# A graph network on one core: the end of layer 1 and the node stage of layer 2 as one stage in chunks

## The chip, the cores and the metric

One core of a Trainium2 chip runs the kernel. The time is device time in microseconds, the median of several executions. Engines: TensorE (PE), VectorE (DVE), ScalarE (ACT), GpSimd (POOL), and SyncE (SP), which here only issues transfers.

## What is computed

Four graph layers on 6250 nodes of 256 features and 100000 edges sorted by destination. Each layer adds to x what it makes of h, the normalized x:

```python
h = relu(layernorm(x)); x = x + segment_sum(edge_weight * (h @ W0)[dst], src) + b0
h = relu(layernorm(x)); x = x + relu(segment_sum(gate * edge_weight1 * (h @ W1[type])[src], dst))
h = relu(layernorm(x)); x = x + gat_softmax_over_all_edges(h) + b2
h = relu(layernorm(x)); x = x + relu(gat_softmax_per_node(h) + b3)
```

Layer 2 (the third) has 4 heads of 64. Its node part makes g = h @ W2 (256 columns) and from it two scores a head, `sum(leaky_relu(g, 0.2) * a_src)` and `sum(leaky_relu(g, 0.2) * a_dst)`. The edge part then takes g and the source scores by edge, and weighs.

## The kernel before

Nodes are held in 49 tiles of 128 (NT = 49, the last one partly filled). `t["x"]` is all of x in SBUF, 128 partitions x 49 x 256; `t["agg"]` holds the sum over the edges, 49 x 272. `program` runs the stages one behind the other; every stage is a block with a barrier of all engines at its end: `prepare`, `nodes` 0, `sorted_edges`, `nodes` 1, `relation_edges`, `nodes` 2, `attention_edges` 2, `middle`, `attention_edges` 3, `finish_local`.

`relation_edges` is layer 1's edge stage. GpSimd gathers rows of msg_table, TensorE adds them up by one-hot matrices, VectorE adds the sums to agg (L1167). Its last step on VectorE updates all of x in one instruction (L1178): x = max(agg, 0) + x over 12544 elements a partition.

`nodes(nc, t, ins, 2)` is layer 2's node stage. VectorE makes the statistics of all 49 tiles in a loop (L539), then mean, variance, and, behind ScalarE's square root (L490), rstd and shift for all tiles (L542 to L550). After that the tiles go through the engines in a software pipeline:

- ScalarE: norm(i) writes h = Relu(rstd * x + shift) into one of two buffers (L497); copy(i-1) takes the transposed tile out of PSUM into hT (L503); take(i-2) takes the product out of PSUM into `row` (L527). `row` has two buffers, and take waits until the store of the tile two before has landed. The order in ScalarE's queue is norm, copy, take.
- TensorE: turn(i), two transposes (L607), then multiply(i-1), two products into one of two banks (L616).
- VectorE, finish(i), each step waiting for the one before: the slope, `max(0.2 * g, g)` (L583); times the two attention vectors, 512 elements (L585); the sums by head (L586); three copies of the scores, each head twice (L590 to L592).
- SyncE stores the row of 264 columns to `head_table` (L449).
- GpSimd adds the bias of layer 2 to x after norm(i) has read it (L472).

The loops over tiles are hardware loops of two tiles except on GpSimd. `attention_edges` gathers from `head_table` (L1291) and begins behind the barrier (L1282).

`nodes` 0 has the same pipeline with the hT copies on VectorE (L560) and GpSimd's bias add (L482), and `nodes` 1 has multiplies out of PSUM on VectorE (L569). `middle`, between layer 2's edges and layer 3's, is already written in chunks of 7 tiles: an update of x by chunk (L1763 and next), statistics, the small operations for the variance (L1772 to L1776), ScalarE's root, then rstd and shift (L1778, L1779), with an operation of GpSimd on 1792 elements beside it. L1326 is ScalarE's Relu of 1024 elements in the edge stages.

## Time and profile before

| | us |
|---|---|
| median of 3 runs (5918.51 to 5928.38) | 5922.31 |
| the profiled execution, its own time | 5924.24 |
| its span | 5922.5 |
| layer 1's edge stage, last add to agg ends | 3379.4 |
| update of all x on VectorE | 13.2 |
| from the update's start to VectorE's first operation on a tile | 39.4 |
| 49 tiles in the pipeline | 136.7 |
| to the first instruction of the edge stage | 2.8 |

Over the whole span TensorE is busy 74%, VectorE 68%, GpSimd 57% and ScalarE 42%. These are means over stages of different kinds; the change lies in a part of 179 us that begins at 3379.4 us. There VectorE is busy 78% of the first 39.4 us and 90% of the tile loop.

### The profile page before, as it was taken

What the parts mean: (1) busy time and instruction counts of PE and PEld (TensorE: products, weight loads), DVE (VectorE), ACT (ScalarE), POOL (GpSimd) and SP (SyncE); (2) the same over time, 40 slices, a digit from 0 to 9 for tenths busy, and PEclk for the clock granted to TensorE, in tenths of its full rate; (3) what the DMA queues carried; (4) which work ended last, traced back from release to release, by engine and by line L of the source; (5) the groups of instructions that cost most, each with busy time, mean ns of one, the idle gap of its engine ahead of it and who ended that gap; (6) DMA issues with size and microseconds to landing.
All of it is one profiled execution on the core that took longest, in us unless ns stands there. A gap on an engine that the chain in (4) does not pass through costs nothing. (4 is left out here: it accounts for less than half of the span.)

```text
span 5922.5 us, 78091 instructions
## 1 busy us (share of the span) xinstructions
PE 4370.1 (74%) x14421; PEld 2705.8 (46%) x14421; DVE 4002.2 (68%) x13205; ACT 2500.4 (42%) x7545; POOL 3350.2 (57%) x3541
## 2 busy tenths in 40 slices
PE   0567888888799998888788664666666557777774
PEld 0335666666444443333333243444444345555553
DVE  0534666676622223666666687888888879999998
ACT  0334676777622221000000044555555466767663
POOL 2277676676000001777777527777777367777772
PEclk9788999999999998666655577777788777777876
DMA  8666777778644444333333313444444345555553
GB/s 258 214 197 190 227 241 225 236 247 256 173 142 151 146 142 138 106 106 105 105 105 105 89 43 108 113 112 112 112 113 112 92 144 162 160 163 161 158 162 111
DMA packets 561542, 894.49 MB, mean 151 GB/s; under 512 B 74871, under 2 KB 426125, under 8 KB 561032
## 3 DMA queue, kind: packets, MB, share of 16 engines
q0 software_dynamic: 160864, 447.24, 25.3%
q1 hardware_dynamic: 371128, 412.98, 23.0%
q10 hardware_dynamic: 29120, 29.82, 1.6%
q14 instruction: 317, 2.60, 0.1%
q8 instruction: 113, 1.85, 0.1%
HBM read 595.34 MB, written 300.29 MB: 151 GB/s over the span
## 5 line engine op out<-in xcount | busy, mean ns | idle before, releaser
L1291 POOL DMA_INDIRECT a_rows<-head_table,a_index x1664 | 1591.6, 956 | 527.8 <-issue 386.5
L1127 POOL DMA_INDIRECT e_rows<-msg_table,e_index x832 | 788.6, 948 | 1129.1 <-DVE e_index L1138 895.9
L1615 PE MATMUL a_psum<-a_rows,a_S 128*128 128x272 f32 (+1 forms) x3328 | 1208.6, 523 | 69.8 <-DVE agg L1510 68.7
L1091 POOL DMA_INDIRECT sorted<-e_sent,e_index x832 | 807.6, 971 | 387.8 <-issue 197.9
L1190 PE MATMUL e_psum<-e_rows,e_S 128*128 128x256 f32 x1664 | 867.4, 636 | 189.2 <-DMA e_rows<-msg_table,e_index 110.6
L1615 PEld LDWEIGHTS a_psum<-a_rows,a_S 128*128 128x128 f32 x3328 | 815.4, 262 | 287.8 <-DVE agg L1510 119.0
L1510 DVE TENSOR_TENSOR agg<-agg,a_psum 128x128 f32 (+2 forms) x3328 | 811.8, 284 | 81.7 <-PE a_psum L1615 63.7
L1190 PEld LDWEIGHTS e_psum<-e_rows,e_S 128*128 128x128 f32 x1664 | 385.9, 284 | 670.9 <-DMA e_rows<-msg_table,e_index 285.4
L627 PE MATMUL n_pm<-agg,n_hT 128*128 128x512 f32 x1568 | 686.4, 596 | 0.0
L922 DVE TENSOR_TENSOR x<-x,e_pred 128x256 f32 x1072 | 450.5, 420 | 298.3 <-PE e_pred L1041 141.4
L1041 PE MATMUL e_pred<-e_back,e_S 128*128 128x256 f32 x2144 | 565.0, 401 | 59.3 <-DVE x L922 45.5
L1167 DVE TENSOR_TENSOR agg<-agg,e_psum 128x128 f32 x1664 | 380.9, 283 | 277.2 <-PE e_psum L1190 269.7
L490 ACT ACT_TABLE_LOAD x2 | 2.6, 1283 | 1280.2 <-DVE n_var L547 1280.2
L1031 PE MATMUL e_pmsg<-agg,e_ST 128*128 x1664 | 468.2, 416 | 83.1 <-ACT e_sent L781 83.0
L1320 ACT ACTIVATE a_S<-col_no,a_stage 128x128 f32<-128x128 f32 x1664 | 508.0, 388 | 0.0
L1041 PEld LDWEIGHTS e_pred<-e_back,e_S 128*128 128x128 f32 x2144 | 404.2, 198 | 192.8 <-issue 91.6
L781 ACT ACTIVATE e_sent<-e_pmsg,edges 128x256 f32<-128x256 f32 x832 | 343.9, 467 | 327.6 <-PE e_pmsg L1031 327.1
L1489 DVE TENSOR_TENSOR a_rows<-a_rows,a_bank_top 128x2048 f32<-128x2048 f32 x208 | 471.9, 2269 | 0.0
L569 DVE TENSOR_TENSOR n_msg<-n_pm,n_gate 128x512 f32<-128x512 f32 x196 | 135.5, 692 | 491.9 <-PE n_pm L627 491.9
L627 PEld LDWEIGHTS n_pm<-agg,n_hT 128*128 128x128 f32 x1568 | 294.7, 191 | 352.4 <-issue 352.4
L1598 PE MATMUL a_bank_join<-ident,a_join_up 1*72 1x1 f32 x208 | 35.8, 172 | 539.8 <-DVE a_join_down L1414 539.8
L1031 PEld LDWEIGHTS e_pmsg<-agg,e_ST 128*128 128x128 f32 x1664 | 333.7, 207 | 151.8 <-issue 110.1
(272 smaller groups left out, 5738.3 us busy)
## 6 DMA issues: line engine op xcount, KB each, us to landing
e_back<-sorted SPq DMA_DIRECT2D x268, 520.0 KB, 4.8
msg_table<-n_msg SPq DMA_DIRECT2D x49, 2048.0 KB, 7.5
a_loc_row<-loc_step SPq DMA_DIRECT2D x104, 512.0 KB
sorted<-zero ACTq DMA_DIRECT2D x28, 1040.0 KB
sorted<-zero SPq DMA_DIRECT2D x28, 1040.0 KB
e_loc_row<-loc_half SPq DMA_DIRECT2D x104, 256.0 KB
a_rows<-head_table,a_index POOLq DMA_INDIRECT x1664
sorted<-e_sent,e_index POOLq DMA_INDIRECT x832
```

The source lines that it names most:

```text
L627: last = nc.tensor.matmul(pm[slot][:, :], hT[:, par, c, :], w[:, c, p * 2 * F:(p + 1) * 2 * F], start=c == 0, stop=c == 1)
L922: nc.vector.tensor_tensor(row, row, p_red[k // 2][:, k % 2 * F:(k % 2 + 1) * F], ALU.add).then_inc(s["added"], 1)
L1031: last = nc.tensor.matmul(p_msg[i % 2][:, g % 2 * F:(g % 2 + 1) * F], ST[:, n % STR, g % 4 * P:(g % 4 + 1) * P], t["agg"][:, bass.ds(tile[ ...
L1041: last = nc.tensor.matmul(p_red[k // 2][:, k % 2 * F:(k % 2 + 1) * F], S[:, q % SR, k, :], back[:, q % BACK, k, 0:F], start=True, stop=True)
L1091: nc.gpsimd.indirect_dma_start(table(g)[:, :], bass.IndirectOffsetOnAxis(ap=index[:, b % 4, k:k + 1], axis=0), sent[:, b % 2, k, :], None) ...
L1127: nc.gpsimd.indirect_dma_start(rows[:, u, g, :], None, t["msg_table"][:, :], bass.IndirectOffsetOnAxis(ap=index[:, u, g:g + 1], axis=0)).t ...
L1190: last = nc.tensor.matmul(p_sum[g // 2][:, g % 2, :], S[:, u % 2, g, :], rows[:, u, g, :], start=True, stop=True)
L1291: nc.gpsimd.indirect_dma_start(rows[:, u, g, 0:F + H], None, t["head_table"][:, :], bass.IndirectOffsetOnAxis(ap=index[:, u, g:g + 1], axi ...
L1320: last = nc.scalar.activation(S[:, u, g, :], t["col_no"][:, :], ACT.Abs, bias=stage[:, u, g, LOC:LOC + 1], scale=-1.0)
L1489: nc.vector.tensor_tensor(feats, feats, weight, ALU.mult).then_inc(s["weighed"], 1)
L1510: nc.vector.tensor_tensor(here[:, cols], here[:, cols], p_sum[g % 4][:, cols], ALU.add).then_inc(s["added"], 1)
L1615: nc.tensor.matmul(p_sum[g % 4][:, 0:WL], S[:, u, g, :], rows[:, u, g, 0:WL], start=True, stop=True).then_inc(s["sum_done"], 1)
```

## The change

`nodes(nc, t, ins, 2)` is replaced by a new stage `score_nodes`, and the update of x at the end of `relation_edges` is moved into it.

- The work goes in chunks of 7 tiles (TC). VectorE updates x for chunk 0 in one instruction. For the other chunks ScalarE replaces agg by Relu(agg), a chunk at a time (`cut`), and GpSimd adds agg to x by tiles (`update`), 14 tiles ahead of its bias add.
- The statistics of tile i + 12 are made in the loop at tile i (AHEAD = 12), variance and scales of chunk c + 1 at tiles 7c + 1 and 7c + 2. ScalarE's root for chunk c + 1 (`deviation`) stands in its queue behind take(7c + 1).
- max(0.2g, g) is written as 0.2g + 0.8 max(g, 0). The linear part goes through the matrix product: eight columns are appended to the weights, W times the attention vectors summed by head, times 0.2, so TensorE's product has 264 columns. `weigh` makes max(g, 0) * 0.8 att straight out of PSUM in one instruction of 512 elements, `add_up` sums by head, and `score` adds the eight columns of PSUM to the sums with three small instructions, which also write the copies.
- Four PSUM banks for the product (two before), four row buffers (two before). A bank is free again when the scores of its tile are made.
- All loops over tiles are unrolled.

```diff
@@ -1175,8 +1175,6 @@
                 dve.wait_ge(zeroed, 2)
                 batches(dve, batch, U)
                 dve.wait_ge(added, NBAT * G * 2)
-                nc.vector.scalar_tensor_tensor(t["x"][:, :, :], t["agg"][:, :, 0:F], 0.0, t["x"][:, :, :], ALU.max, ALU.add).then_inc(zeroed, 1)
-                dve.wait_ge(zeroed, 3)
             @block.tensor
             def _(pe):
...
+def score_nodes(nc, t, ins):
+    TC, HEADS, RR = 7, 4, 4
+    NC, REP, D = NT // TC, H // HEADS, F // HEADS
+    WS = F + 2 * HEADS
+    AHEAD = 12
...
+        with nc.Block() as block:
+            @block.sync
+            def _(sp):
+                sp.dma_start(w[:, :, 0:F], ins["L2_gnn_W"].rearrange("(c p) o -> p c o", p=P)).then_inc(s["w_in"], 16)
+                a = ins["L2_gnn_att"]
+                for k in range(2):
+                    sp.dma_start(att[:, k, :].rearrange("p (h d) -> p h d", h=HEADS),
+                                 a[0, :, k * D:(k + 1) * D].partition_broadcast(P)).then_inc(s["att_in"], 16)
+                sp.dma_start(bias[:, :], ins["L2_gnn_b"].partition_broadcast(P)).then_inc(s["bias_in"], 16)
+                for i in range(NT):
+                    sp.wait_ge(s["scored"], 3 * i + 1)
+                    sp.dma_start(head_rows[:, i, :], row[:, i % RR, :]).then_inc(stored[i % RR], 16)
+                for k in range(RR):
+                    sp.wait_ge(stored[k], 16 * ((NT - k + RR - 1) // RR))
+            @block.gpsimd
+            def _(pool):
+                def update(i):
+                    pool.wait_ge(s["cut"], i // TC)
+                    nc.gpsimd.tensor_tensor(t["x"][:, i, :], t["x"][:, i, :], t["agg"][:, i, 0:F], ALU.add).then_inc(s["updated"], 1)
+                for i in range(TC, AHEAD + 2):
+                    update(i)
+                pool.wait_ge(s["bias_in"], 16)
+                for i in range(NT):
+                    if i + AHEAD + 2 < NT:
+                        update(i + AHEAD + 2)
+                    pool.wait_ge(normed[i % 2], i // 2 + 1)
+                    last = nc.gpsimd.tensor_tensor(t["x"][:, i, :], t["x"][:, i, :], bias[:, :], ALU.add)
+                last.then_inc(s["biased"], 1)
+                pool.wait_ge(s["biased"], 1)
+            @block.vector
+            def _(dve):
+                link = Chain(dve, s["chain"])
+                def bn(i):
+                    if i >= TC:
+                        dve.wait_ge(s["updated"], i - TC + 1)
+                    nc.vector.bn_stats(stats[:, i, :], t["x"][:, i, :]).then_inc(s["stat_done"], 1)
+                def variance(c):
+                    st, k = stats[:, c * TC:(c + 1) * TC, :], c % 2
+                    dve.wait_ge(s["stat_done"], (c + 1) * TC)
+                    freed(dve, s["std_ready"], c - 1)
+                    link(nc.vector.tensor_tensor(diff[:, k, :], st[:, :, 1], st[:, :, 4], ALU.subtract))
+                    nc.vector.tensor_tensor(mean[:, k, :], st[:, :, 1], st[:, :, 4], ALU.add)
+                    link(nc.vector.tensor_tensor(var[:, k, :], st[:, :, 2], st[:, :, 5], ALU.add))
+                    link(nc.vector.scalar_tensor_tensor(diff[:, k, :], diff[:, k, :], 0.25, diff[:, k, :], ALU.mult, ALU.mult))
+                    nc.vector.scalar_tensor_tensor(var[:, k, :], var[:, k, :], 1.0 / F, diff[:, k, :], ALU.mult, ALU.add).then_inc(s["var_ready"], 1)
+                def scales(c):
+                    some, k = slice(c * TC, (c + 1) * TC), c % 2
+                    dve.wait_ge(s["std_ready"], c + 1)
+                    link(nc.vector.reciprocal(rstd[:, some], std[:, k, :]))
+                    nc.vector.scalar_tensor_tensor(shift[:, some], mean[:, k, :], -0.5, rstd[:, some], ALU.mult, ALU.mult).then_inc(s["scale_ready"], 1)
+                def weigh(i):
+                    dve.wait_ge(taken[i % RR], i // RR + 1)
+                    freed(dve, s["parted"], i)
+                    nc.vector.scalar_tensor_tensor(weighed[:, :, :], pm[i % RR][:, 0:F].unsqueeze(1).to_broadcast([P, 2, F]), 0.0, att[:, :, :],
+                                                   ALU.max, ALU.mult).then_inc(s["weighing"], 1)
+                def add_up(i):
+                    dve.wait_ge(s["weighing"], i + 1)
+                    nc.vector.reduce_sum(part[:, i % 2, :].rearrange("p (k h) -> p k h", k=2),
+                                         weighed[:, :, :].rearrange("p k (h d) -> p k h d", h=HEADS), AX.X).then_inc(s["parted"], 1)
+                def score(i):
+                    dve.wait_ge(s["parted"], i + 1)
+                    outs = row[:, i % RR, F:F + H], t["src_score"][:, i, :], t["dst_score"][:, i, :]
+                    for k, out in zip((0, 0, 1), outs):
+                        some = slice(k * HEADS, (k + 1) * HEADS)
+                        nc.vector.tensor_tensor(out.rearrange("p (h r) -> p h r", r=REP), pm[i % RR][:, F:WS][:, some].unsqueeze(2).to_broadcast([P, HEADS, REP]),
+                                                part[:, i % 2, some].unsqueeze(2).to_broadcast([P, HEADS, REP]), ALU.add).then_inc(s["scored"], 1)
+                nc.vector.memset(eps[:, :], 1e-5).then_inc(s["eps_set"], 1)
+                link(nc.vector.scalar_tensor_tensor(t["x"][:, 0:TC, :], t["agg"][:, 0:TC, 0:F], 0.0, t["x"][:, 0:TC, :], ALU.max, ALU.add))
+                for i in range(TC):
+                    bn(i)
+                variance(0)
+                dve.wait_ge(s["w_in"], 16)
+                dve.wait_ge(s["att_in"], 32)
+                for c in range(2):
+                    link(nc.vector.tensor_tensor(folded[:, :, :], w[:, c, 0:F].unsqueeze(1).to_broadcast([P, 2, F]), att[:, :, :], ALU.mult))
+                    link(nc.vector.reduce_sum(w[:, c, F:WS].rearrange("p (k h) -> p k h", k=2), folded[:, :, :].rearrange("p k (h d) -> p k h d", h=HEADS), AX.X))
+                link(nc.vector.tensor_scalar_mul(w[:, :, F:WS], w[:, :, F:WS], 0.2))
+                nc.vector.tensor_scalar_mul(att[:, :, :], att[:, :, :], 0.8).then_inc(s["folds_set"], 1)
+                scales(0)
+                for i in range(TC, AHEAD):
+                    bn(i)
+                dve.wait_ge(s["folds_set"], 1)
+                for i in range(NT):
+                    weigh(i)
+                    if i + AHEAD < NT:
+                        bn(i + AHEAD)
+                    if i % TC == 1 and i // TC + 1 < NC:
+                        variance(i // TC + 1)
+                    add_up(i)
+                    if i % TC == 2 and i // TC + 1 < NC:
+                        scales(i // TC + 1)
+                    score(i)
+                dve.wait_ge(s["scored"], 3 * NT)
+            @block.scalar
+            def _(act):
+                def deviation(c):
+                    act.wait_ge(s["var_ready"], c + 1)
+                    nc.scalar.activation(std[:, c % 2, :], var[:, c % 2, :], ACT.Sqrt, bias=eps[:, 0:1]).then_inc(s["std_ready"], 1)
+                def copy(i):
+                    freed(act, prod[(i - 2) % RR], (i - 2) // RR + 1)
+                    act.wait_ge(turned[i % 2], i // 2 + 1)
+                    nc.scalar.copy(hT[:, i % 2, :, :].rearrange("p c n -> p (c n)"), pT[i % 2][:, 0:F]).then_inc(copied[i % 2], 1)
+                def take(i):
+                    act.wait_ge(prod[i % RR], i // RR + 1)
+                    freed(act, stored[i % RR], 16 * (i // RR))
+                    nc.scalar.copy(row[:, i % RR, 0:F], pm[i % RR][:, 0:F]).then_inc(taken[i % RR], 1)
+                def cut(c):
+                    some = t["agg"][:, c * TC:(c + 1) * TC, 0:F]
+                    nc.scalar.activation(some, some, ACT.Relu).then_inc(s["cut"], 1)
+                cut(1)
+                act.wait_ge(s["eps_set"], 1)
+                deviation(0)
+                cut(2)
+                for i in range(NT):
+                    c = i // TC
+                    act.wait_ge(s["scale_ready"], c + 1)
+                    freed(act, turned[i % 2], i // 2)
+                    nc.scalar.activation(h[:, i % 2, :], t["x"][:, i, :], ACT.Relu, bias=shift[:, i:i + 1], scale=rstd[:, i:i + 1]).then_inc(normed[i % 2], 1)
+                    if i >= 1:
+                        copy(i - 1)
+                    if i >= 2:
+                        take(i - 2)
+                    if i % TC == 3 and c + 1 < NC:
+                        deviation(c + 1)
+                    if i % TC == 0 and c + 3 < NC:
+                        cut(c + 3)
+                copy(NT - 1)
+                take(NT - 2)
+                take(NT - 1)
+            @block.tensor
+            def _(pe):
+                def turn(i):
+                    pe.wait_ge(normed[i % 2], i // 2 + 1)
+                    freed(pe, copied[i % 2], i // 2)
+                    for c in range(2):
+                        last = nc.tensor.transpose(pT[i % 2][:, c * P:(c + 1) * P], h[:, i % 2, c * P:(c + 1) * P], t["ident"][:, :])
+                    last.then_inc(turned[i % 2], 1)
+                def multiply(i):
+                    pe.wait_ge(copied[i % 2], i // 2 + 1)
+                    freed(pe, s["scored"], 3 * (i - RR + 1))
+                    for c in range(2):
+                        last = nc.tensor.matmul(pm[i % RR][:, 0:WS], hT[:, i % 2, c, :], w[:, c, :], start=c == 0, stop=c == 1)
+                    last.then_inc(prod[i % RR], 1)
+                pe.wait_ge(s["folds_set"], 1)
+                turn(0)
+                for i in range(1, NT):
+                    turn(i)
+                    multiply(i - 1)
+                multiply(NT - 1)
...
             sorted_edges(nc, t, ins)
         nodes(nc, t, ins, 1)
         relation_edges(nc, t, ins)
-        nodes(nc, t, ins, 2)
+        score_nodes(nc, t, ins)
         attention_edges(nc, t, ins, 2)
         middle(nc, t, ins)
         attention_edges(nc, t, ins, 3)
```

## Rows read from the trace of the kernel before

**Rows 1.** Windows: stretch, length, busy us (instructions) by engine, clock, DMA share, GB/s
```profile
core 0: us, PE busy (x) PEld busy (x) DVE busy (x) ACT busy (x) POOL busy (x), PEclk, DMA share, GB/s
3379.41:3418.79 39.38, 3.69 (x11) 2.71 (x12) 31.41 (x59) 4.33 (x9) 2.13 (x3) 0.50 0.06 17
3418.79:3555.45 136.66, 88.92 (x284) 56.84 (x283) 122.83 (x294) 55.44 (x141) 38.70 (x46) 0.72 0.14 48
3555.45:3558.24 2.79, 0.00 (x0) 0.00 (x0) 0.01 (x1) 0.00 (x0) 0.00 (x0) 0.50 0.14 50
...
3399.00:3400.00 1.00, 0.00 (x0) 0.00 (x0) 1.00 (x4) 0.00 (x0) 0.00 (x0) 0.50 0.05 18
```

**Rows 2.** Groups, 3414 to 3556 us: busy us, mean ns, idle before
```profile
L585 DVE TENSOR_TENSOR n_weighed<-n_act_h,n_att 128x512 f32<-128x512 f32 x49 | 47.3, 965 | 1.7
...
L472 POOL TENSOR_TENSOR x<-x,n_bias 128x256 f32<-128x256 f32 x49 | 40.8, 834 | 131.1 <-ACT n_h L497 131.1
L586 DVE TENSOR_REDUCE n_score<-n_weighed 128x8 f32<-128x512 f32 x49 | 33.6, 686 | 1.7
...
L583 DVE SCALAR_TENSOR_TENSOR n_act_h<-n_row 128x256 f32<-128x256 f32 x49 | 26.8, 547 | 8.3 <-ACT n_row L527 4.7 <-issue 3.4
L527 ACT ACTIVATE n_row<-n_pm 128x256 f32<-128x256 f32 x49 | 18.8, 384 | 77.4 <-DMA head_table<-n_row 75.0 <-PE n_pm L616 2.4
...
L590 DVE COPY dst_score<-n_score 128x8 f32 (+1 forms) x49 | 8.4, 171 | 6.7
```

**Rows 3.** Timeline of VectorE over one tile: start us, us
```profile
3420.93 0.42 DVE L583 SCALAR_TENSOR_TENSOR n_act_h<-n_row 128x256 f32<-128x256 f32 x1
...
3421.38 0.69 DVE L585 TENSOR_TENSOR n_weighed<-n_act_h,n_att 128x512 f32<-128x512 f32 x1
...
3422.11 0.69 DVE L586 TENSOR_REDUCE n_score<-n_weighed 128x8 f32<-128x512 f32 x1
3422.83 0.17 DVE L590 COPY dst_score<-n_score 128x8 f32<-128x8 f32 x1
...
3423.25 0.42 DVE L583 SCALAR_TENSOR_TENSOR n_act_h<-n_row 128x256 f32<-128x256 f32 x1
```

**Rows 4.** Timeline where the stage's parts begin and end
```profile
3379.41 13.22 DVE L1178 SCALAR_TENSOR_TENSOR x<-agg,x 128x12544 f32<-128x12544 f32 x1
...
3394.17 16.11 DVE L539 BATCH_NORM_STATS2 n_stats<-x  x49 [0.25 <-issue]
...
3414.08 0.21 DVE L550 SCALAR_TENSOR_TENSOR n_shift<-n_mean,n_rstd 128x49 f32<-128x49 f32 x1
...
3558.24 0.53 POOL L1282 MEMSET a_rows<- 128x512 f32 x1 [12.17 <-POOLq L70]
```

**Rows 5.** Groups of the middle stage, shapes kept apart
```profile
L1772 DVE TENSOR_TENSOR m_diff<-m_stats 128x7 f32<-128x7 f32 x7 | 7.1, 1013 | 0.2
L1779 DVE SCALAR_TENSOR_TENSOR m_shift<-m_mean,m_rstd 128x7 f32<-128x7 f32 x7 | 4.6, 659 | 0.2
...
L1775 DVE SCALAR_TENSOR_TENSOR m_diff<-m_diff 128x7 f32<-128x7 f32 x7 | 1.2, 170 | 0.2
```

**Rows 6.** Single lines: ns min/median/max, first and last start us
```profile
L1763 DVE TENSOR_TENSOR agg<-agg,m_m x7: 2010/2018/4911, 4653.2 to 4734.8; 128x1792 f32<-128x1792 f32 x7
...
L569 DVE TENSOR_TENSOR n_msg<-n_pm,n_gate x196: 690/692/693, 1618.8 to 2320.0; 128x512 f32<-128x512 f32 x196
...
L560 DVE COPY n_hT<-n_pT x98: 423/425/426, 194.8 to 2293.4; 128x256 f32<-128x256 f32 x98
...
L482 POOL TENSOR_TENSOR x<-x,n_bias x49: 722/727/733, 194.0 to 257.3; 128x256 f32<-128x256 f32 x49
...
L1326 ACT ACTIVATE a_S<-a_S,ones x208: 1131/1143/1151, 3574.6 to 5840.1; 128x1024 f32<-128x1024 f32 x104
```

**Rows 7.** Timeline of TensorE, two turns at the low clock
```profile
3418.06 0.63 PE L607 MATMUL n_pT<-ident,n_h 128*128 128x128 f32 x2
...
3420.19 0.45 PE L607 MATMUL n_pT<-ident,n_h 128*128 128x128 f32 x2
```

More of the change, by code:

```diff
@@ L1194, in _, with sb, bank, both @@
                 batches(pe, batch, U)
+def score_nodes(nc, t, ins):
[3 more added lines that the diff above has]
+    AHEAD = 12
+    ctx = ExitStack()
+    with ctx:
+        def sb(n, shape, dt=F32):
+            return ctx.enter_context(nc.sbuf_tensor("n2_" + n, shape, dt))
+        def bank(n):
+            return ctx.enter_context(nc.psum_tensor("n2_" + n, [P, 512], F32))
+        sem = ctx.enter_context(semaphores(nc, "n2_"))
+        def both(n):
+            return [sem(n + "0"), sem(n + "1")]
+        w, att, folded, bias = sb("w", [P, 2, WS]), sb("att", [P, 2, F]), sb("folded", [P, 2, F]), sb("bias", [P, F])
+        stats = sb("stats", [P, NT, 6])
+        mean, diff, var, std = (sb(n, [P, 2, TC]) for n in ("mean", "diff", "var", "std"))
+        rstd, shift, eps = sb("rstd", [P, NT]), sb("shift", [P, NT]), sb("eps", [P, 1])
+        h, hT, row = sb("h", [P, 2, F]), sb("hT", [P, 2, 2, P]), sb("row", [P, RR, F + H])
+        weighed, part = sb("weighed", [P, 2, F]), sb("part", [P, 2, 2 * HEADS])
+        pT, pm = [bank(f"pT{i}") for i in range(2)], [bank(f"pm{i}") for i in range(RR)]
+        names = ["chain", "w_in", "att_in", "bias_in", "folds_set", "eps_set", "updated", "cut", "stat_done", "var_ready", "std_ready", "scale_ready",
+                 "weighing", "parted", "scored", "biased"]
+        s = {n: sem(n) for n in names}
+        normed, turned, copied = both("normed"), both("turned"), both("copied")
+        prod, taken, stored = ([sem(f"{n}{k}") for k in range(RR)] for n in ("prod", "taken", "stored"))
+        head_rows = t["head_table"].rearrange("(t p) f -> p t f", p=P)
+        with nc.Block() as block:
[147 more added lines that the diff above has]
+                multiply(NT - 1)
```

## The prediction

> **What bounds the kernel now.** I read the stage by windows first: the change touches only what lies between the last aggregation add of layer 1 (3379.41 us) and the first instructions of layer 2's edge stage (3558.24 us). The reader is to see three stretches in it [rows 1]: 39.38 us in which TensorE, ScalarE and GpSimd are nearly idle and VectorE works alone; 136.66 us of the tile loop, VectorE busy 122.83 of them, TensorE 88.92, ScalarE 55.44, GpSimd 38.70; and 2.79 us of closing. Together 178.8 us. The stages before and after depend on this one only through its end (the gathers read head_table), so what it gets shorter, the kernel gets shorter.
>
> Then the groups of the loop [rows 2]: VectorE's multiply of 512 elements takes 965 ns on average and the slope 547 ns, ScalarE's take waits 75.0 us for the store of the row. Then one tile in order of time [rows 3]: the starts are 0.45, 0.73, 0.72 and 0.42 us apart, 2.32 us to the next tile, in a stretch where no operation is long. The loop's mean is 136.66 / 49 = 2.79 us. The difference of 0.47 is mostly waiting inside VectorE's instructions: (965 - 692) + (547 - 420) = 0.40 us a tile, where 692 and 420 are what such shapes take undisturbed [rows 2, 3, 6]. The operations that are stretched have two inputs in SBUF, and GpSimd's bias add runs at the same time (834 ns on average there, 727 where VectorE has no such work [rows 2, 6]). The reduction, with one input, is never stretched (686 ns), nor is layer 0's copy out of PSUM, beside the same adds of GpSimd (423 to 426 ns in all 98 of layers 0 and 1, the adds 722 to 733) [rows 2, 6]. So VectorE is the bound in both stretches.
>
> **The ramp, from 3379.41 to the first tile on VectorE: 39.4 us now.** Removed: the one update of all x, 13.22 us [rows 4], and the statistics of all 49 tiles ahead of the loop, 16.11 us [rows 4]. What stands there instead, on VectorE unless said:
> - closing of the edge block and opening of the new one: 3394.17 - 3379.41 - 13.22 = 1.54 us [rows 4].
> - update of chunk 0, 1792 elements, two inputs: 2.02 us [rows 6]. GpSimd has nothing yet: it waits for ScalarE's cut of chunk 1.
> - statistics of 7 tiles at 16.11 / 49 = 0.33 us: 2.4.
> - variance of chunk 0: five small dependent operations of 0.17 us with 0.03 between: 1.0. They have two SBUF inputs and meet GpSimd's seven updates of chunk 1 (7 x 0.73 = 5.1 us from about 3.4, when the cut is done). A 7-element operation in the middle stage waits like that: 1.01 us on average instead of 0.17 [rows 5]. The updates left when the variance starts at 6.0 are three, so I take 3 x 0.73 = 2.2 us more; none is the low end.
> - weights folded: two multiplies of 512 (0.69) and two reductions (0.69), 2.8 us; the factor 0.2 on 16 columns, 0.2; the factor 0.8 on 512 elements, one input, not shown: between 0.2 and 0.69, I take 0.4. The weights have been asked for at about 1.1; before, the transfers of the four loads were quiet 6 us after the first issue [rows 1], and they are needed at 9.2. Nothing.
> - scale and shift: 0.4 us. ScalarE's root and its table load lie under the folding.
> - from the scales to the first tile on VectorE: now 3418.79 - 3414.29 = 4.5 us [rows 1, 4]. New in it is ScalarE's cut(3), which stands behind norm(0) on its engine: norm(1), and TensorE's turn(1) and multiply(0) behind it, wait for it. 1024 elements take 1.14 us [rows 6], 1792 so 1.8 to 2.0. I take 1.8: 6.3.
> Sum: 1.5 + 2.0 + 2.4 + 3.2 + 3.4 + 0.4 + 6.3 = 19.2 us (16.9 without the waits for GpSimd). Gained 20.2.
>
> **The loop, 136.7 us now.** Per tile VectorE starts: weigh reads 512 elements out of PSUM with att from SBUF: 0.69 us, as the multiply out of PSUM in layer 1 [rows 6]; the max rides along, as the slope's two operations ride in one instruction (0.42 for 256 elements, and 0.69 for 512 with one). The next instruction doesn't depend on it and starts 0.05 earlier. The slope of its own (0.45) is gone. Reduction 0.72, three scores 0.08 apart and 0.1 to close them, 0.34 (now 0.42 with the waits [rows 3]). That is 0.64 + 0.72 + 0.34 = 1.7 us, x49 = 83. Statistics of 37 tiles, 0.36 with a wait: 13. Variance and scales of six chunks: 6 x 1.4 = 8. Together 105 us if nothing waits.
>
> Waits: (a) six operations of a chunk have two SBUF inputs, and GpSimd now has two adds a tile (2 x 0.73 = 1.46 us of about 2.4). I take 1.5 us a chunk, two of its adds: 9; bounds 0 and 6 x 6 x 0.73 = 26. (b) ScalarE's deviation(c+1) stands between take(7c+1) and take(7c+2) in its queue and waits for the variance, which VectorE makes after weigh(7c+1). From then VectorE has 0.72 + 0.3 us of work, while ScalarE goes through the root 0.3, norm 0.6, copy 0.36, take 0.38 and the hand-overs, 1.9 us: 0.9 us late, six times, 5 us. (c) cuts 4 to 6 hold ScalarE's queue 1.8 us each; it has gained about that much lead by then; I take 2. (d) In the last 12 tiles VectorE has 1.7 us, and TensorE sets the pace where its clock is low: its turns start 2.13 us apart when tiles queue up at the low level [rows 7]. Taking half of that 12 x 0.4: 2. Sum 105 + 9 + 5 + 2 + 2 = 123; (b) and (a) overlap in part, as GpSimd empties its queue while VectorE waits: I take 120 us, 2.45 a tile. Gained 17.
>
> The granted clock in the loop is 0.72 [rows 1], a mix of 1.2 and 2.4 GHz, between TensorE pauses of about 1 us behind every tile. At the low level 2.13 us, plus 3% for 264 columns instead of 256, is below 2.45, so TensorE doesn't bind except in (d). ScalarE: 1.34 + (6 x 1.8 + 7 x 0.3) / 49 = 1.6 us a tile. Four row buffers instead of two take away the take's wait for the store (the 75.0 us), which bound nobody: VectorE was later still. GpSimd: 1.46 us of 2.45.
>
> Whether weigh is held by GpSimd no row shows: it has one input in PSUM, one in SBUF. Bounds: 0, and the 273 ns that the old multiply lost [rows 2], 13.4 us in all. I take 0, because of the rows with one SBUF input above. The Trainium skill (SBUF — State Buffer, "SBUF: two separate sides") says the port pair shared with GpSimd is an exclusive lock that VectorE needs with two SBUF inputs or in its two-port modes; by that weigh and scores are free.
>
> **Close.** 2.8 us as now: the last store's landing and the barrier. GpSimd's last add follows norm(48) and is over before VectorE's tail.
>
> **Sum.** 39.4 + 136.7 + 2.8 = 178.8 becomes 19.2 + 120 + 2.8 = 142: 37 us less. The profiled execution took 5924.2 us (span 5922.5), 2 us above the median of 5922.3; so 5887 against it, 5885 against the median. Predicted: 5886.
>
> **Rivals.**
> 1. The waits are small: no lock waits in ramp or loop, and ScalarE's lead covers the deviation. Ramp 16.9, loop 108: 51 us less, 5873. For it: GpSimd idles between norm and norm. Against: the small operations of the middle stage, 1.01 us for 0.17 [rows 5].
> 2. Lockstep: ScalarE's queue (deviation, cut) and TensorE's low clock add up rather than hide, or weigh is stretched like the old multiply; either gives about 2.75 us a tile, loop 135: 22 us less, 5902. For it: the loop now is as much a ring as the new one. Against: four PSUM banks let TensorE run three tiles ahead.
> 3. Slower: GpSimd's two adds a tile hold VectorE each for its whole length, weigh and reduction included. 1.46 us a tile less the 0.2 counted is 1.25 x 49 = 61: 24 us slower, 5948. It decides from 37 / 49 = 0.76 us of added wait a tile, one add held in full every tile. Against: 686 ns for every reduction, 425 for every copy out of PSUM beside GpSimd's adds [rows 2, 6].
> 4. Reading PSUM costs more than reading SBUF, as a fixed term of each of four such reads a tile. By the rows it is 692 ns out of PSUM against 686 out of SBUF for 512 elements [rows 2, 6], 6 ns x 196 = 1 us: 5887, inside the forecast. The Trainium skill (VectorE: DVE Perf Modes, "The TRN2 errata") gives a fixed term of 120 cycles for PSUM against 58 for SBUF, at 0.96 GHz 0.065 us a read; by that, an estimate from the page, 13 us of the gain go and the time is 5899. The two rows speak against it.
> 5. No change: the gain is given back because the code of 49 unrolled tiles has to be fetched while the engines wait, 37 / 49 = 0.76 us a tile: 5924. The middle stage is unrolled the same way, and its small operations still follow each other without such gaps; nothing else speaks for it.
>
> **Numbers.** Forecast 0.55 (5877 to 5896), rival 1 0.16, rival 2 0.17, rival 4 0.03, rival 3 0.04, rival 5 0.05. Range 5870 to 5906: it takes in rivals 1, 2 and 4 and leaves out 0.09 and the tails. A change of this kernel below 0.2% (12 us) can't be told from none. Faster by more 0.91, within it 0.05, slower 0.04.
>
> **What would show it.** The first weigh about 19 us after the edge stage's last add (over 25: the ramp is wrong); weigh at 0.69 us in every tile (if stretched, rival 2 or 3); small variance operations of up to 0.9 us; a gap of about 0.9 us on VectorE, ended by ScalarE's take, in tile 7c+2; 2.45 us from weigh to weigh on average; the stage 142 us long, all others unchanged within a few us.

## The result

The changed kernel takes 5871.9 us in the median (5863.5 to 5888.7, five runs) against 5922.3: a ratio of 0.9915, 95% interval 0.9896 to 0.9934. The forecast was 5886, range 5870 to 5906; the gain is 50 us where the sum had 37. The profiled span is 5870.2 us against 5922.5.

The stage, by the same windows as before [rows 1]; here the edge stage's last add ends at 3383.91 us:

```profile
core 0: us, PE busy (x) PEld busy (x) DVE busy (x) ACT busy (x) POOL busy (x), PEclk, DMA share, GB/s
3383.91:3404.11 20.20, 3.62 (x11) 2.74 (x12) 12.34 (x28) 9.15 (x12) 9.87 (x14) 0.50 0.13 34
3404.11:3506.45 102.34, 69.00 (x284) 50.69 (x283) 95.63 (x324) 58.36 (x150) 53.99 (x77) 0.85 0.19 64
3506.45:3509.09 2.64, 0.00 (x0) 0.00 (x0) 0.00 (x1) 0.00 (x0) 0.00 (x0) 0.50 0.14 51
```

The ramp went from 39.4 to 20.2 us, the loop from 136.7 to 102.3, the close from 2.8 to 2.6: 125.2 us instead of 178.8, 53.6 less. The span fell by 52.3; the 1.3 us between them lie in the other stages. In the profiles shown here the edge stage's last add ends anywhere from 3377 to 3394 us, in kernels that don't differ ahead of it. So below the stage's length is compared, and the kernels' times only with their interval.

VectorE's and GpSimd's groups in the loop (busy us, mean ns, idle before), to be held against [rows 2]:

```profile
L1263 POOL TENSOR_TENSOR x<-x,n_bias 128x256 f32<-128x256 f32 x46 | 33.4, 727 | 40.2 <-ACT n_h L1370 40.0
L1296 DVE SCALAR_TENSOR_TENSOR n_weighed<-n_pm,n_att 128x512 f32<-128x512 f32 x49 | 33.4, 682 | 7.9 <-ACT n_row L1355 7.9
...
L1254 POOL TENSOR_TENSOR x<-x,agg 128x256 f32<-128x256 f32 x31 | 22.5, 726 | 0.0
...
L1290 DVE SCALAR_TENSOR_TENSOR n_shift<-n_mean,n_rstd 128x7 f32<-128x7 f32 x6 | 3.0, 504 | 0.2
...
L1280 DVE TENSOR_TENSOR n_diff<-n_stats 128x7 f32<-128x7 f32 x6 | 1.0, 170 | 0.2
```

L1296 is weigh. It has 682 ns on average and never more than 692, where the old multiply had 965 and the slope 547 beside it. GpSimd now has up to two adds a tile (L1254, L1263) and neither is stretched: 727 ns against 834. L1290 writes the shift: 504 ns for seven elements, the one small operation of the loop that is held. L1280 begins the variance and isn't (170 ns).

The ramp in order of time (start us, us), to be held against [rows 4]:

```profile
3383.00 0.91 DVE L1167 TENSOR_TENSOR agg<-agg,e_psum 128x128 f32 x4 [2.32 <-PE e_psum L1188]
...
3387.31 2.02 DVE L1314 SCALAR_TENSOR_TENSOR x<-agg,x 128x1792 f32<-128x1792 f32 x1
...
3389.04 4.96 POOL L1254 TENSOR_TENSOR x<-x,agg 128x256 f32<-128x256 f32 x7 [10.45 <-ACT agg L1360]
...
3392.59 0.76 DVE L1282 TENSOR_TENSOR n_var<-n_stats 128x7 f32<-128x7 f32 x1
...
3394.15 0.69 DVE L1321 TENSOR_TENSOR n_folded<-n_w,n_att 128x512 f32<-128x512 f32 x1
...
3398.92 1.68 ACT L1360 ACTIVATE agg<-agg 128x1792 f32<-128x1792 f32 x1
...
3404.11 0.69 DVE L1296 SCALAR_TENSOR_TENSOR n_weighed<-n_pm,n_att 128x512 f32<-128x512 f32 x1 [4.09 <-ACT n_row L1355]
```

The reader sees the barrier (3383.91 to 3387.31), GpSimd's seven updates beside the variance's five operations, of which three take 0.64 to 0.76 us instead of 0.17, the start of the folding at 3394.15, and ScalarE's cut(3) at 3398.92 in front of the first tile.

The tile that carries a variance (7c + 1), and an ordinary one; [rows 3] has the old one:

```profile
3406.22 0.69 DVE L1296 SCALAR_TENSOR_TENSOR n_weighed<-n_pm,n_att 128x512 f32<-128x512 f32 x1 [0.16 <-ACT n_row L1355]
...
3407.28 0.17 DVE L1280 TENSOR_TENSOR n_diff<-n_stats 128x7 f32<-128x7 f32 x1
...
3408.06 0.68 DVE L1302 TENSOR_REDUCE n_part<-n_weighed 128x8 f32<-128x512 f32 x1
3408.18 0.30 ACT L1345 ACTIVATE n_std<-n_var,n_eps 128x7 f32<-128x7 f32 x1 [1.99 <-DVE n_var L1284]
...
3409.05 0.73 POOL L1263 TENSOR_TENSOR x<-x,n_bias 128x256 f32<-128x256 f32 x1 [3.06 <-ACT n_h L1370]
...
3409.53 0.69 DVE L1296 SCALAR_TENSOR_TENSOR n_weighed<-n_pm,n_att 128x512 f32<-128x512 f32 x1 [0.45 <-ACT n_row L1355]
```

And an ordinary tile, then one of the last twelve, which carry no statistics:

```profile
3413.86 0.68 DVE L1296 SCALAR_TENSOR_TENSOR n_weighed<-n_pm,n_att 128x512 f32<-128x512 f32 x1
3414.46 0.42 DVE L1274 BATCH_NORM_STATS2 n_stats<-x 128x6 f32<-128x256 f32 x1
...
3414.79 0.67 DVE L1302 TENSOR_REDUCE n_part<-n_weighed 128x8 f32<-128x512 f32 x1
...
3415.72 0.68 DVE L1296 SCALAR_TENSOR_TENSOR n_weighed<-n_pm,n_att 128x512 f32<-128x512 f32 x1
...
3503.05 0.68 DVE L1296 SCALAR_TENSOR_TENSOR n_weighed<-n_pm,n_att 128x512 f32<-128x512 f32 x1
...
3504.71 0.68 DVE L1296 SCALAR_TENSOR_TENSOR n_weighed<-n_pm,n_att 128x512 f32<-128x512 f32 x1
```

An ordinary tile with statistics takes 1.86 us: 0.60, 0.33 and 0.93 from start to start. One without takes 1.66. The variance tile takes 3.31: five more operations, then 0.45 us of waiting for ScalarE's take. The wait is the one that was foreseen: ScalarE waits for the variance (1.99 us in its row), makes the root, norm, copy and take, and is late. In the same tile GpSimd stands idle for 3.06 us, until the next norm. No add of GpSimd runs beside the variance, and so it isn't held; the run with the root moved, below, bears this out.

### The profile page after: what moved, and what is told of

It reads as the page before. It is cut to its first block and busy times, and to the rows that moved or that the text cites. A ratio compares the mean times of both kernels' runs of the same rounds, so it can differ in the third digit from the quotient of the medians.

```text
span 5870.2 us, 77418 instructions
## 1 busy us (share of the span) xinstructions
PE 4399.3 (75%) x14421; PEld 2723.7 (46%) x14421; DVE 3958.9 (67%) x13203; ACT 2509.6 (43%) x7557; POOL 3359.5 (57%) x3583
## 5 line engine op out<-in xcount | busy, mean ns | idle before, releaser
L1188 PE MATMUL e_psum<-e_rows,e_S 128*128 128x256 f32 x1664 | 897.1, 655 | 157.4 <-DMA e_rows<-msg_table,e_index 94.9
L1360 ACT ACTIVATE agg<-agg 128x1792 f32<-128x1792 f32 x6 | 10.2, 1693 | 1058.1 <-PEq L70 1058.1
```

Source lines behind the costliest of these rows:

```text
L1188: last = nc.tensor.matmul(p_sum[g // 2][:, g % 2, :], S[:, u % 2, g, :], rows[:, u, g, :], start=True, stop=True)
```

## The experiments

Lengths in us, each from one profile, from the end of the edge stage's last add; the ratio is to the kernel before in the same rounds. The lines of code shown with the runs are shortened.

| kernel | ramp | loop | a tile | stage | ratio (95%) |
|---|---|---|---|---|---|
| before | 39.4 | 136.7 | 2.79 | 178.8 | |
| changed | 20.2 | 102.3 | 2.09 | 125.2 | 0.9915 (0.9896 to 0.9934) |
| changed, again | 20.2 | 102.3 | 2.09 | 125.1 | 0.9916 (0.9903 to 0.9929) |
| folded slope alone | 42.3 | 105.5 | 2.15 | 150.6 | 0.9951 (0.9934 to 0.9968) |
| chunks, old slope | 19.0 | 140.2 | 2.86 | 161.8 | 0.9952 (0.9935 to 0.9968) |
| updates on VectorE | 16.8 | 112.7 | 2.30 | 132.2 | 0.9913 (0.9896 to 0.9929) |
| two row buffers | 20.1 | 112.2 | 2.29 | 134.9 | 0.9913 (0.9896 to 0.9929) |
| weigh from SBUF | 20.0 | 104.2 | 2.13 | 126.8 | 0.9898 (0.9882 to 0.9915) |
| third add on GpSimd | 20.5 | 102.1 | 2.08 | 125.2 | 0.9920 (0.9902 to 0.9937) |
| third add, weigh from SBUF | 20.5 | 114.2 | 2.33 | 137.3 | 0.9938 (0.9921 to 0.9956) |
| root one tile later | 20.0 | 97.9 | 2.00 | 120.6 | 0.9903 (0.9886 to 0.9919) |
| cuts later | 18.9 | 102.5 | 2.09 | 124.1 | 0.9908 (0.9892 to 0.9925) |
| combined | 16.2 | 98.4 | 2.01 | 117.3 | 0.9901 (0.9884 to 0.9918) |
| combined, again | 16.3 | 98.1 | 2.00 | 117.0 | 0.9895 (0.9881 to 0.9909) |

Where a kernel was profiled twice its stage agrees within 0.3 us. The intervals of the ratios are 8 to 11 us to either side, so of two variants whose stages differ by less, the ratios don't tell which is faster: with the updates on VectorE the stage is 7 us longer, and the ratio is the changed kernel's. Such differences are read from the stage alone.

**One part alone: the folded slope.** In the kernel before:

```diff
-    step(scalar_tensor_tensor(act_h, feats, 0.2, feats, mult, max))
-    step(tensor_tensor(weighed, act_h, att, mult))
+    step(scalar_tensor_tensor(weighed, pm[par][:, 0:F], 0.0, att, max, mult))
...
-    tensor_copy(dst_score, dup[1]); tensor_copy(src_score, dup[0]); tensor_copy(row[F:F+H], dup[0])
+    tensor_tensor(dst_score, lin[1], dup[1], add) (and src_score, row, with lin[0])
```

(The eight columns are folded ahead of the loop, and TensorE waits for the scores before it fills a bank again.)

> The kernel before with one part of the change alone: the slope's linear part out of eight folded columns, weigh and scores straight out of PSUM; update and statistics of all x stay ahead of the loop, two PSUM banks and two row buffers stay. Theory (the loop was shortened mainly because the slope is gone and weigh is no longer held): ramp 3.5 us longer for the folding, loop from 136.7 to about 101 us (2.05 a tile, by the ring over two row buffers: store 1.9, take 0.4, VectorE 1.7 in two tiles), kernel about 5890. Rival (the chunks and the deeper buffers made the loop fast): loop above 120 us, kernel above 5910.

Ramp 2.9 us longer, loop 105.5: near the theory's 3.5 and 101, far from the rival's 120. This part alone takes 31.2 us off the loop. The loop's window and its waits (total us, times, longest):

```profile
3427.41:3532.91 105.50, 67.54 (x284) 44.04 (x283) 84.75 (x245) 55.42 (x141) 33.50 (x46) 1.00 0.18 62
...
ACT n_row L528 <- DMA head_table<-n_row: 44.5, 47, 1.7
PE n_pm L625 <- DVE n_row L598: 35.1, 47, 1.0
...
DVE n_weighed L590 <- ACT n_row L528: 15.9, 46, 3.8
```

VectorE waits for the take in nearly every tile, the take for the store of the row two tiles back. TensorE waits for the scores of two tiles back too, for its bank, but its product is there before the store has landed: the take waits for the product twice and for the store 47 times. So this version is bound by the ring over its two row buffers, no more by VectorE's work, 84.8 us of 105.5, nor by its two banks.

**The other part alone: chunks with the old slope.**

```diff
-    scalar_tensor_tensor(weighed, pm[i % RR][:, 0:F], 0.0, att, max, mult)
+    link(scalar_tensor_tensor(act_h, g, 0.2, g, mult, max))        # g = row[:, i % RR, 0:F]
+    tensor_tensor(weighed, act_h, att, mult)
```

> The changed kernel with the slope as before: max(0.2g, g) from row into a buffer, then the multiply of 512 elements with both inputs in SBUF, copies of the scores; no folding. Theory: VectorE has 2.13 us a tile for the scores, 0.3 for the statistics, 0.2 for chunks and 0.5 to 1.0 of waits for GpSimd's two adds, 3.1 to 3.5 us a tile; the ramp is 3.5 us shorter; the stage takes 170 to 190 us, the kernel 5917 to 5937, so nothing or almost nothing is left of the gain. Rival (waits for GpSimd are small even so, as in the changed kernel): 2.7 us a tile, the kernel 5898.

The ramp is 20.4 us shorter than before; the loop, which now holds the statistics, is only 3.5 longer: the stage gains 17 us. The expectation had waits of 0.5 to 1.0 us a tile for GpSimd; the groups show less:

```profile
L1299 DVE TENSOR_TENSOR n_weighed<-n_act_h,n_att 128x512 f32<-128x512 f32 x49 | 41.0, 836 | 1.7
L1264 POOL TENSOR_TENSOR x<-x,n_bias 128x256 f32<-128x256 f32 x46 | 39.9, 868 | 65.2 <-ACT n_h L1367 65.2
...
L1298 DVE SCALAR_TENSOR_TENSOR n_act_h<-n_row 128x256 f32<-128x256 f32 x49 | 23.2, 473 | 7.7 <-ACT n_row L1352 7.7
```

and one line with ns min/median/max:

```profile
L1312 DVE COPY dst_score<-n_part x49: 156/164/719, 3415.7 to 3553.3; 128x8 f32<-128x8 f32 x49
```

(836 - 692) + (473 - 420) = 0.20 us a tile, and the three copies 0.16 together ((240 + 217 + 213) - (171 + 171 + 165) ns), beside two adds of GpSimd, where before it was 0.40 and one add. The copies have one input, in SBUF, and eight elements, and still some are held (719 ns where 164 is the median): not only operations with two inputs in SBUF collide with GpSimd's adds. Both theories missed, the first by the size of the waits, the second by leaving out the statistics.

**The row buffers.**

```diff
-    sp.dma_start(head_rows[:, i, :], row[:, i % RR, :]).then_inc(stored[i % RR], 16)
+    sp.dma_start(head_rows[:, i, :], row[:, i % 2, :]).then_inc(stored[i % 2], 16)
```

(and the same in take and score)

> The changed kernel with two row buffers instead of four; the four PSUM banks stay. Theory (with two rows the ring store, take, weigh, reduction, score over two tiles sets the pace: 1.9 + 0.4 + 0.7 + 0.3 + 0.7 + 0.3 = 4.3 us for two tiles, more than VectorE's own 2.09 a tile): loop from 102 to 108 to 112 us, ScalarE's take waits for the store in most tiles, the stage 131 to 135 us, the kernel 5878 to 5882. Rival (row buffers don't matter, only what VectorE does): loop 102 to 104.

Loop 112.2, stage 134.9, at the theory's edge. The waits in the loop, and the last line for the changed kernel:

```profile
ACT n_row L1355 <- DMA head_table<-n_row: 27.9, 29, 1.9
...
DVE n_weighed L1296 <- ACT n_row L1355: 15.7, 31, 4.1
...
DVE n_weighed L1296 <- ACT n_row L1355: 7.9, 12, 4.1
```

In the changed kernel the take's wait for the store is 2.9 us and VectorE's wait for the take, the first tile's 4.1 included, 7.9. The buffers are worth 9.7 us here. In the prediction they were worth nothing, which was right for the kernel before and wrong once VectorE had become faster. The parts don't simply add up: the slope alone gave 28.2 us with two row buffers, the chunks with four 17.0, together 45.2, and the whole change gave 53.6. The 8.4 missing come only where both are there, and most of them are the row buffers' 9.7, which need the faster VectorE to be worth anything. What the two more PSUM banks are worth in the changed kernel no run took apart.

**Who makes the updates.** Chunks 1 to 6 by one instruction of VectorE each, in place of ScalarE's cut and GpSimd's adds:

```diff
-    if i >= TC: dve.wait_ge(s["updated"], i - TC + 1)
+    if i >= TC and i % TC == 0:
+        link(scalar_tensor_tensor(x[:, i:i + TC], agg[:, i:i + TC, 0:F], 0.0, x[:, i:i + TC], max, add))
```

> The changed kernel with the updates of x for chunks 1 to 6 on VectorE, one instruction of 2.02 us a chunk in the loop, in place of ScalarE's cut and GpSimd's adds. Theory (VectorE bounds the loop): 6 x 2.0 = 12 us longer, less 1 to 3 us of waits for GpSimd and of ScalarE's cut in the ramp (1.7): kernel 5880 to 5883. Rival (VectorE's waits for ScalarE leave room): less than 5 us longer, 5877 or under.

The stage is 7.0 us longer: the loop 10.4, the ramp 3.4 shorter (no cut in front of the first tile, and no GpSimd beside the first variance). Five of the six updates lie in the loop, 2.54 us each where 2.02 is undisturbed, 12.7 together, and the loop grows by nearly that: VectorE sets its pace. The stage lies between the theory's 8 to 11 us and the rival's 5; GpSimd's part in the change is worth 7 us.

**Is weigh held by GpSimd's adds?** In the changed kernel 37 of the 49 weighs run while a GpSimd add does, and none takes over 692 ns. Three kernels go further. First weigh reads g from `row`:

```diff
-    scalar_tensor_tensor(weighed, pm[i % RR][:, 0:F], 0.0, att, max, mult)
+    scalar_tensor_tensor(weighed, row[:, i % RR, 0:F], 0.0, att, max, mult)
```

> The changed kernel, but weigh reads g from its copy in row (SBUF) instead of from PSUM; same shape, same result. Theory (two inputs in SBUF are held by GpSimd's adds, one is not): weigh goes from 0.68 us to 1.0 or 1.1 us on average with a maximum near 1.4, the loop grows by 15 to 20 us, the kernel takes 5887 to 5892. Rival (GpSimd is simply idle when VectorE needs it, whatever the operands): weigh stays at 0.69, the kernel within 3 us of the changed one, 5872.

ns min/median/max, first and last start:

```profile
L1296 DVE SCALAR_TENSOR_TENSOR n_weighed<-n_row,n_att x49: 678/682/1257, 3406.9 to 3509.3; 128x512 f32<-128x512 f32 x49
...
L1263 POOL TENSOR_TENSOR x<-x,n_bias x49: 716/731/1228, 3401.8 to 3501.7; 128x256 f32<-128x256 f32 x49
```

Some weighs are held for up to 0.58 us, but the median isn't: 743 ns on average, loop 1.9 us longer. Neither theory had this, the first having put the loop 15 to 20 us up. The collisions are real and fall on both sides (GpSimd's bias add has 866 ns on average); in this order of work they cost VectorE little. So a second pair, with a third add on GpSimd in each tile:

```diff
+    nc.gpsimd.tensor_tensor(extra[:, 0, :], extra[:, 1, :], extra[:, 2, :], ALU.add)    # 128 elements
```

> The changed kernel with a third add on GpSimd in every tile, 128 elements of scratch, both inputs in SBUF, so that it is busy 90% of the loop. Theory (an operation of VectorE with one input in PSUM isn't held): weigh and the reduction stay at 0.68 us, the small operations of variance and scales are stretched to 0.3 to 0.6 us, loop 104 to 108 us. Rival (weigh was short only because GpSimd was often idle): weigh 0.8 us or more, loop above 108.

> The third add on GpSimd and weigh reading g from SBUF. Theory (two inputs in SBUF are held, by an amount set by how busy GpSimd is): weigh 0.9 to 1.1 us on average and GpSimd's adds above 0.9, loop 115 to 125 us. Rival (the wait falls on GpSimd alone, which has time): weigh 0.75, loop within 3 us of the run with the third add alone.

With weigh from PSUM, and then with weigh from SBUF:

```profile
L1302 DVE SCALAR_TENSOR_TENSOR n_weighed<-n_pm,n_att x49: 674/680/693, 3399.5 to 3499.9; 128x512 f32<-128x512 f32 x49
...
L1265 POOL TENSOR_TENSOR n_extra<-n_extra x49: 445/456/488, 3389.2 to 3492.5; 128x128 f32<-128x128 f32 x49
```

```profile
L1302 DVE SCALAR_TENSOR_TENSOR n_weighed<-n_row,n_att x49: 678/797/1255, 3400.9 to 3513.3; 128x512 f32<-128x512 f32 x49
...
L1265 POOL TENSOR_TENSOR n_extra<-n_extra x49: 447/900/954, 3390.6 to 3504.7; 128x128 f32<-128x128 f32 x49
```

From PSUM weigh never leaves 674 to 693 ns, GpSimd's add never 445 to 488, and the loop doesn't change (102.1). From SBUF the same weigh has 891 ns on average, the scratch add a median of 900 instead of 456, and the loop takes 12.1 us more, 10.2 of them in weigh itself. Both stay a little under the theory's 0.9 us and 115. GpSimd is busy 71% of the first loop, not the 90% that was expected, and 79% of the second; 43 of the 49 weighs from PSUM run while an add does. That settles the step that the prediction took without a row: with one input in PSUM and one in SBUF, VectorE and GpSimd don't hold each other. The Trainium skill (SBUF — State Buffer, "SBUF: two separate sides") has a lock on a port pair that both use: a VectorE operation with two SBUF inputs contends for it with a GpSimd operation that reads SBUF, one in a two-port mode with any, and whichever starts first has it for its whole length. These runs agree: two SBUF inputs are held by up to 0.58 us, less than one add of 0.73, and one beside PSUM isn't. In the run from PSUM the small operations were stretched less than expected (the shift 285 ns on average, the variance none).

**Moving what is late.** ScalarE's root one tile later:

```diff
-    if i % TC == 3 and c + 1 < NC: deviation(c + 1)        # ScalarE
+    if i % TC == 4 and c + 1 < NC: deviation(c + 1)
...
-    if i % TC == 2 and i // TC + 1 < NC: scales(i // TC + 1)   # VectorE
+    if i % TC == 3 and i // TC + 1 < NC: scales(i // TC + 1)
```

> The changed kernel with ScalarE's root of chunk c+1 one tile later in its queue (behind take(7c+2)) and the scales one tile later on VectorE. Theory (GpSimd's adds held the small variance operations so little because ScalarE stood in the root's wait just then, made no norm, and so GpSimd had nothing to add): ScalarE's wait for the variance (23.4 us in six) goes to near 0, VectorE's waits for take fall by 1 to 2 us, and the small variance operations are now stretched, some to 0.6 or 0.7 us: loop 100 to 102 us. Rival (GpSimd's adds never meet them, whatever ScalarE does): variance operations stay at 0.17, loop 99 to 100.

```profile
ACT n_std L1345 <- DVE n_var L1284: 12.8, 6, 3.5
...
ACT n_h L1370 <- DVE n_shift L1290: 7.7, 6, 2.0
DVE n_weighed L1296 <- ACT n_row L1355: 4.7, 3, 4.1
```

```profile
L1281 DVE TENSOR_TENSOR n_mean<-n_stats 128x7 f32<-128x7 f32 x6 | 2.0, 329 | 0.2
...
L1280 DVE TENSOR_TENSOR n_diff<-n_stats 128x7 f32<-128x7 f32 x6 | 1.3, 220 | 0.2
```

The loop falls by 4.4 us to 97.9, more than expected: VectorE waits for the take almost only at the first tile (4.1 of the 4.7), 3.2 us less, and the shift, 504 ns before, isn't held any more (167 ns), 2.0 less. The theory on GpSimd holds in kind: once ScalarE goes on, GpSimd has adds to make beside the variance, and L1281 and L1280 have 329 and 220 ns instead of 170. It cost 1.3 us in all six chunks. ScalarE's wait for the variance was halved, to 12.8 us, not ended.

The cuts at tile 7c + 2 instead of 7c (`if i % TC == 2 and c + 3 < NC: cut(c + 3)`):

> The changed kernel with ScalarE's cut(c+3) at tile 7c+2, behind take(7c), instead of at tile 7c, so cut(3) is out of the way of the first tile. Theory: the ramp is 1.7 us shorter (20.2 to 18.5), the loop within 1 us: the stage 123 to 124. Rival (another engine is as late at the start): ramp less than 0.5 us shorter, or the loop gives it back as the cuts now fall where ScalarE has no lead: stage 125 or more.

Ramp 1.3 us shorter, loop 0.2 longer, stage 124.1: as expected but for 0.4 us of the ramp (1.7 was expected).

**The combined version.** Both moves, and

```diff
+    # relation_edges: load W2 and att, then on VectorE, ahead of its batches
+    folded = w2 * att2; w2[:, c, F:F+8] = reduce_sum(folded); w2[...] *= 0.2; att2 *= 0.8
...
     cut(1)
+    nc.scalar.activation(warm[:, :], eps[:, :], ACT.Sqrt)     # loads the table early
```

> Both of the moves above, and the folding of the weights moved into layer 1's edge stage (its loads too), with ScalarE's table for the root loaded right after cut(1). Theory: the folding's 3.4 us and the table's 1.3 leave the ramp and are hidden in the edge stage, whose length is set by GpSimd's gathers: ramp 20.2 - 1.7 - 3.1 = 15.4 us, loop 100 to 102, stage 118 to 120 us, 5 to 7 us less than the changed kernel. Rival (the edge stage gets longer by the folding, or GpSimd's updates of chunk 1 become the next thing that is late in the ramp): stage over 122 us, or the edge stage 3 us longer.

> The combined version again (root one tile later, cuts out of the way of the first tile, folding in the edge stage, table early). Theory: stage 117 us, 8 us less than the changed kernel on the same chip, ratio to the kernel before 0.9895. Rival (the 8 us of the stage are lost outside it, for one in the edge stage that now folds): no difference to the changed kernel within 3 us.

Stage 117.3 and 117.0 us, 8 less than the changed kernel, about 4 in the ramp and 4 in the loop. The rival named what is late next, but the stage stayed under its 122: without the folding, ScalarE's root waits directly for the first variance, which GpSimd's updates of chunk 1 stretch:

```profile
3394.62 0.65 DVE L1293 TENSOR_TENSOR n_mean<-n_stats 128x7 f32<-128x7 f32 x1
...
3395.38 0.58 DVE L1295 SCALAR_TENSOR_TENSOR n_diff<-n_diff 128x7 f32<-128x7 f32 x1
3396.00 0.65 DVE L1296 SCALAR_TENSOR_TENSOR n_var<-n_var,n_diff 128x7 f32<-128x7 f32 x1
3396.68 0.30 ACT L1349 ACTIVATE n_std<-n_var,n_eps 128x7 f32<-128x7 f32 x1 [3.61 <-DVE n_var L1296]
...
3402.83 0.69 DVE L1308 SCALAR_TENSOR_TENSOR n_weighed<-n_pm,att 128x512 f32<-128x512 f32 x1 [3.78 <-ACT n_row L1359]
```

In the rounds that it shared with the changed kernel its median is 5862.0 against 5875.2 us; the ratios' intervals, 0.9881 to 0.9909 and 0.9903 to 0.9929, overlap at their ends. That the stage is 8 us shorter is shown by both profiles; how much of it the kernel keeps is less sure. The folding stands on VectorE ahead of the edge stage's first batch, and the first add comes 34.8 us after VectorE's last operation of `nodes` 1, in both profiles, where it came after 31.4 in the others. From that operation to the last add it is 1058.2 and 1057.9 us, against 1056.6 and 1056.9 in the changed kernel's two profiles, and 1056.1 to 1058.5 over all the profiles with the changed kernel's edge stage. So most of the 3.4 us is hidden there; that 1 us or so of it stays can't be told from scatter.

> The changed kernel once more, on the chip and in the rounds of the next one. Theory: stage 125 us, ratio to the kernel before 0.991. Rival (its gain depended on the chip): ratio above 0.994.

Stage 125.1, ratio 0.9916: as the first time.

## Why the prediction was right, and where it was not

The direction and the mechanism came out: VectorE bounded both parts of the stage (busy 31.41 of the ramp's 39.38 us [rows 1], which is 80% and not 78%, and 90% of the loop), and what was taken from it is what was gained. The size was less good. The stage was summed to 142 us and is 125.2, so 16.8 us of its gain were missing, all in the loop: 120 forecast, 102.3 measured, a gain of 34 us there where 17 was forecast. The kernel's 5871.9 lies outside the 5877 to 5896 that had the most weight and 2 us inside the range. That it is inside is luck: 5922.3 less the 53.6 us of the stage would be 5868.7, just outside. The time falls on rival 1 (5873), which had 0.16, but its parts don't fit: its ramp was 16.9 and its loop 108; in the ramp there are waits for GpSimd, which it had at none, and ScalarE's lead doesn't cover the root, as it does there.

- **Ramp, 19.2 forecast, 20.2 measured.** Term by term from the timeline: barrier and opening 3.4 (1.5 forecast), update 2.1 (2.0), statistics 2.4 (2.4), variance with the waits for GpSimd 2.4 (3.2), folding 3.4 (3.4), scales 0.7 (0.4), to the first tile 5.8 (6.3). The barrier is the miss, and the profile shows why. At its end of the edge stage GpSimd has a closing instruction, DRAIN, of 22.7 us; here it is in the changed kernel and in the one before (ns min/median/max, first and last start us):

```profile
L1118 POOLq DRAIN  x1: 22722/22722/22722, 3363.6 to 3363.6; - x1
...
L1118 POOLq DRAIN  x1: 22747/22747/22747, 3359.2 to 3359.2; - x1
```

  It ends 2.4 us after the last add in the changed kernel (3386.33), 2.6 us after it in the kernel before (3381.93), and the barrier waits for it. Before, that end lay under the update of 13.2 us, so the price read there, 1.5 us, held no wait for it.
- **Loop, work without waits: 105 forecast, 96.5 measured.** A tile without statistics has 1.66 us (1.7), x49 = 81.3. A tile with statistics has 1.86: the statistics cost 0.20 us each, 7.4 for 37, not 0.36 and 13. They stand between weigh and the sums, which start 0.71 us after weigh without them and 0.93 with them (0.60 to the statistics, 0.33 more to the sums). Variance and scales come to 7.8 (8).
- **Loop, waits: 15 forecast, 5.8 measured.** This is the step that failed most. (a) GpSimd's hold on the small operations was put at 9 us and is 6 x (504 - 170) ns = 2.0, all of it on the shift. The prediction took its rate from GpSimd's share of the time, as if it were busy at random. But the variance comes when ScalarE stands in its wait for that very variance, makes no norm, and GpSimd has nothing to do; the run with the root moved shows the other side. (b) ScalarE's lateness behind the root was put at 0.9 us and is 0.45; with the smaller waits of other tiles VectorE's waits for the take are 7.9 - 4.1 = 3.8 us. (c) and (d), the cuts and TensorE's low clock, cost nothing that shows: the last nine tiles go at 1.66 us, and with the cuts moved the loop is as long.
- **Weigh free of GpSimd**: right, and shown by the pair of runs with the third add. **PSUM no dearer than SBUF** (rival 4 wrong): weigh's median is 680 ns from PSUM and 682 from SBUF, and the three score adds out of PSUM have 0.15 to 0.17 us like the old copies out of SBUF. By the fixed terms of the Trainium skill (VectorE: DVE Perf Modes, "The TRN2 errata"), 120 cycles from PSUM and 58 from SBUF, a read would be dearer by 0.065 us, an estimate from the page; measured, there is no such difference.
- **Row buffers bound nobody**: right for the kernel before, but the sum gave the two more of them nothing. Had the change kept two, 9.7 us of the gain would not have come.
- **Rival 2** (lockstep) has no support: 2.09 us a tile. **Rival 3** needed 0.76 us of added wait a tile; even with GpSimd busy 90.1 of 114.2 us and weigh from SBUF it is 0.24. **Rival 5** (the unrolled code has to be fetched) needed 0.76 us too: in the last nine tiles VectorE's operations follow each other without a gap, 1.66 us a tile.

The profile before was enough for more of this than was made of it: that the small operations' waits depend on who else is waiting at that moment could be read out of the order of the queues, not out of busy shares.

## What to carry to other kernels

Count first what the bounding engine can be rid of: the slope, written so that its linear part rides in the matrix product, gave 28 us alone. Then look at what its operands share with a busy neighbour: reading PSUM in place of SBUF was free, and with it weigh took no harm from GpSimd's adds; that placing was worth 1.9 us here and 12.1 with GpSimd busier. Estimate waits from the order of the queues at the moment they fall, since an engine that is waiting for the same event disturbs nobody. And after a bound has been moved, ask again which ring is next: the row buffers that hid nothing before were worth 10 us after.

## What the runs showed of the hardware

- Two operations that each have two inputs in SBUF, one on VectorE and one on GpSimd, delay each other: weigh 678 to 1255 ns beside adds of 0.46 and 0.73 us, GpSimd's add of 128 elements 447 to 954 beside weighs of 0.68. A copy of eight elements from SBUF to SBUF on VectorE was held too, 719 ns for 164. With one of VectorE's inputs in PSUM both keep their time within 3% of the median on VectorE and within 7% on GpSimd.
- TensorE's granted clock was 1.00, the level of 2.4 GHz throughout, in the loop of the folded slope alone (TensorE busy 67.5 of 105.5 us, its waits for the scores 1.0 us at the most), and a mix of 2.4 and 1.2 GHz, 0.85, in the changed kernel's (busy 69.0 of 102.3). There it has five pauses of 3.7 to 5.6 us, in which ScalarE waits for a variance and makes no norm; this is the end of one:

```profile
3424.09 0.29 PEld L1389 LDWEIGHTS n_pT<-ident,n_h 128*128 128x128 f32 x2 [5.35 <-ACT n_h L1370]
```

  It was 0.72 in the old loop [rows 1], busy 88.9 of 136.7. In the combined version it was 0.93:

```profile
3402.83:3501.21 98.38, 64.55 (x284) 45.98 (x283) 94.53 (x324) 60.08 (x151) 54.71 (x79) 0.93 0.19 67
```

What the lower clock cost no run took apart. It can't be much here: behind the first tile VectorE's waits for the take, the only way in which TensorE can be late for it, are 3.8 us in the changed kernel's loop.

- GpSimd's closing DRAIN of the edge stage takes 22.7 us and ends 7.7 us after its last gather was issued, 2.2 to 2.6 us after the last add on VectorE, in all fourteen profiles. A barrier waits for it.
- A small instruction between two dependent ones costs less than its own duration: 0.20 us for statistics of 0.41 us, between weigh and the sums.
